# LSTM passes of a graph and expert network: one program without barriers, input splitting on GpSimd

## The chip, the cores and the metric

The kernel runs on one core of one Trainium2 chip. The metric is the device time of one execution in microseconds. Engines are named as in the profile: PE (TensorE, matmul), PEld (its weight loads), DVE (VectorE), ACT (ScalarE), POOL (GpSimd), SP (SyncE, here only DMA issues).

## The reference

Input x is 128 batches x 128 nodes x 128 features in float32. Four residual blocks follow each other, each on the layer-normalised x: graph attention, a mixture of 6 experts, a graph convolution with LSTM, and a mixture of 8 experts with a shared one. The change touches the LSTM of the third block. There `h` is the result of two graph convolutions, and four LSTMs with their own weights run over it, one after the other, on windows of length p = 1, 2, 3, 4:

```
for p in range(1, MAX_SKIP + 1):
    nw = Tv // p
    wins = h[:, :nw * p, :].reshape(Bv * nw, p, Hd)
    last = _lstm_last(Wih[p - 1], Whh[p - 1], bih[p - 1], bhh[p - 1], wins)
    h = h.at[:, arange(nw) * p + (p - 1), :].set(last.reshape(Bv, nw, Hd))
# one step of _lstm_last
    i, f, gg, o = split(x_t @ Wih.T + h @ Whh.T + bias, 4)
    c = sigmoid(f) * c + sigmoid(i) * tanh(gg)
    h = sigmoid(o) * tanh(c)
```

Pass p needs what pass p - 1 wrote, but only of the same batches.

## The kernel before, in words

`build` writes eight stages, each a block in which every engine has its own program; at the end of a block the engines meet. The LSTM is the stage from L1345 to L1547. `Y` holds h for all batches, features on the partitions, and is updated in place.

Each pass p is a block of its own, ahead of which `renew_semaphores` (L129, called at L1365) clears the semaphores and sets a barrier. A pass works through batches in turns of two halves, u = 0 and 1, of `nbc` batches each (4, 8, 8, 16), so that one half is n = 512, 512, 336, 512 columns; there are 16, 8, 8, 4 turns. A turn has p steps j, and the item (turn, j, u) is the unit in all programs, in the order u = 0, u = 1 within each j.

Precision: a float32 product is made of three matmuls (`product`, L250 to L255), for which each operand is split into a high part (a cast to float32r) and a low part (the difference). For an item

- TensorE (L1431 to L1448) waits for the inputs' low part, then multiplies inputs by weights for the active gates (3 at j = 0, 4 after it; a gate is 3 matmuls into a PSUM bank, two sets of four banks for the halves), waits for the low part of the hidden state if j > 0, and multiplies that.
- ScalarE (L1464 to L1479) first waits until the output of the item two before is made, since the gates' tiles are reused; then applies sigmoid or tanh to each gate (L1469), makes the high part of the inputs of the same half's next item (L1462, passes 2 to 4), and takes the tanh of the cell (L1478).
- VectorE (L1505 to L1543) multiplies i by g (L1513 at j = 0, L1515 after it), f by the cell (L1517), adds (L1519), makes the inputs' low part for the next item (L1502; in pass 1 also the high part, L1500), and then the output: at the last step straight into Y (L1542), before it the hidden state (L1534) with its high (L1537) and low part (L1539).
- GpSimd has no program here.

In pass 1 both items' cell tanh and outputs come after both items' gates (`finished`, L1409). There is one pair of input tiles `xs` per half, so the inputs of an item can only be made once TensorE is done with those before. At the head of a pass ScalarE casts the weights (L1458) and VectorE makes their low part (L1495), and both make the first two inputs. All four passes' weights were loaded once, 2 MB, in the stage before (L1233).

Elsewhere, for the rows below: the stage of the six experts has GpSimd making low parts (L1131, L1137), while VectorE works at L1165 (a PSUM bank and an SBUF tile) and L1171 (two SBUF tiles); the stage after the LSTM has GpSimd splitting weights (L1670, L1672).

Of the kernel before, what the change touches and what calls it, by code (L numbers as in the profile page):

```python
# [28 lines left out]
P = 128  # L29
# [83 lines left out]
def build(nc, xT, small, edges, ids, ffn0, lstm, ffn1, out):  # L113
    ctx = ExitStack()
    with ctx:
# [1082 lines left out]
        lstm_sb = take(LSTM_COLS)  # L1198
        at = SKIPS * 8 * D
        bih, bhh = lstm_sb[:, at:at + 4 * SKIPS], lstm_sb[:, at + 4 * SKIPS:at + 8 * SKIPS]  # L1200
        bias_g = take(4 * SKIPS)
        take = carve()
# [9 lines left out]
        with nc.Block() as block:  # L1212
# [18 lines left out]
            @block.sync  # L1231
            def _(sp):
                sp.dma_start(lstm_sb, lstm).then_inc(s_lstm, 16)  # L1233
                with sp.Fori(0, BLOCKS) as j:
                    sp.dma_start(rows_dram.rearrange("(n q p) c -> p n q c", p=P, q=NQ)[:, bass.ds(j, 1)],
                                 fill[:, :, :]).then_inc(s_fill, 16)

            @block.vector
            def _(dve):
# [42 lines left out]
                dve.wait_ge(s_lstm, 16)  # L1282
# [65 lines left out]
        unused = take(SKIPS)  # L1348
        cell = [take(W) for _ in range(2)]
        xs = [[take(W, dt=F32R) for _ in range(2)] for _ in range(2)]  # L1350
        hs = [[take(W, dt=F32R) for _ in range(2)] for _ in range(2)]
        ws = take(2, 2, 4 * D, dt=F32R)
        i_, f_, g_, o_ = range(4)
        for p in range(1, SKIPS + 1):
            nw = P // p
            nbc = {1: 4, 2: 8, 3: 8, 4: 16}[p]
            n = nbc * nw
            turns = B // nbc // 2

            def active(j):  # L1360


                return (i_, g_, o_) if j == 0 else (i_, g_, f_, o_)

            renew_semaphores()  # L1365
            with nc.Block() as block:
                w_high = sem(f"l{p}_w_high")
                w_low = sem(f"l{p}_w_low")
                done = [steps(f"l{p}_done{k}", 2 * p) for k in range(4)]
                ready = [steps(f"l{p}_ready{k}", 2 * p) for k in range(4)]  # L1370
                xs_high = steps(f"l{p}_xs_high", 2 * p)
                xs_low = steps(f"l{p}_xs_low", 2 * p)
                part_ready = steps(f"l{p}_part_ready", 2 * p)
                cell_ready = steps(f"l{p}_cell_ready", 2 * p)
                tcell_ready = steps(f"l{p}_tcell_ready", 2 * p)
                hid_ready = steps(f"l{p}_hid_ready", 2 * p)
                hs_high = steps(f"l{p}_hs_high", 2 * p)
                hs_low = steps(f"l{p}_hs_low", 2 * p)

                def item(it, j, u):
                    return it * (2 * p) + (2 * j + u)

                def late(it, j, u):
                    return it * (2 * (p - 1)) + (2 * (j - 1) + u)

                def early(it, j, u):
                    return it * (2 * (p - 1)) + (2 * j + u)

                def of_gate(k, it, j, u):

                    return late(it, j, u) if k == f_ else item(it, j, u)

                def at_step(it, j, u):

                    return Y3[:, bass.ds((it * 2 + u) * nbc, nbc), j:j + (nw - 1) * p + 1:p]

                def flat(t):
                    return t[:, 0:n]  # L1400

                def by_batch(t):
                    return t[:, 0:n].rearrange("p (a b) -> p a b", a=nbc)

                def following(it, j):

                    return (it, j + 1) if j + 1 < p else (it + 1, 0)

                def finished(u):  # L1409


                    return (u,) if p > 1 else ((), (0, 1))[u]

                def over_items(eng, body):

                    with eng.Fori(0, turns - 1) as it:
                        for j in range(p):
                            for u in range(2):
                                body(it, j, u, True)
                    for j in range(p):  # L1420
                        for u in range(2):
                            body(turns - 1, j, u, j + 1 < p)

                @block.tensor
                def _(pe):
                    for k in range(4):
                        done[k].open(pe)
                    pe.wait_ge(w_high, 1)
                    pe.wait_ge(w_low, 1)

                    def body(it, j, u, more):  # L1431
                        m = item(it, j, u)
                        pe.wait_ge(xs_low.sem, xs_low.done(m))
                        for k in active(j):

                            before = of_gate(k, it, j, u) - 2
                            pe.wait_ge(ready[k].sem, ready[k].done(before))
                            w = slice(k * D, (k + 1) * D)
                            last = product(flat(banks[4 * u + k]), ws[:, 0, 0, w], ws[:, 1, 0, w],
                                           flat(xs[u][0]), flat(xs[u][1]), True, j == 0)  # L1440
                            if j == 0:
                                last.then_inc(done[k].sem, 1)
                        if j > 0:
                            pe.wait_ge(hs_low.sem, hs_low.done(late(it, j, u)))
                            for k in active(j):
                                w = slice(k * D, (k + 1) * D)
                                product(flat(banks[4 * u + k]), ws[:, 0, 1, w], ws[:, 1, 1, w],
                                        flat(hs[u][0]), flat(hs[u][1]), False, True).then_inc(done[k].sem, 1)  # L1448

                    over_items(pe, body)  # L1450

                @block.scalar
                def _(act):
                    for s in ready + [tcell_ready]:
                        s.open(act)
                    for t in range(2):
                        at = lstm_sb[:, ((t * SKIPS + p - 1) * 4) * D:((t * SKIPS + p) * 4) * D]
                        last = nc.scalar.copy(ws[:, 0, t, :], at)  # L1458
                    last.then_inc(w_high, 1)

                    def high(it, j, u):
                        nc.scalar.copy(by_batch(xs[u][0]), at_step(it, j, u)).then_inc(xs_high.sem, 1)  # L1462

                    def body(it, j, u, more):  # L1464
                        m = item(it, j, u)
                        act.wait_ge(hid_ready.sem, hid_ready.done(m - 2))
                        for k in active(j):
                            act.wait_ge(done[k].sem, done[k].done(of_gate(k, it, j, u)))
# [4 lines left out]
                        if more and p > 1:  # L1473
                            high(*following(it, j), u)
# [8 lines left out]
                    if p > 1:  # L1483
                        for u in range(2):
                            high(0, 0, u)
# [961 lines left out]
```

## Time and profile before

| what | value |
|---|---|
| median of 3 runs | 2774.22 us (2773.47 to 2779.99) |
| the profiled execution, its time | 2773.19 us |
| its span | 2771.3 us |
| PE busy | 2302.1 us, 83% |
| DVE busy | 2116.0 us, 76% |
| ACT busy | 1713.6 us, 62% |
| POOL busy | 897.8 us, 32% |
| the LSTM's passes, first matmul to last | 1085.7 to 1176.1, 1183.9 to 1317.4, 1324.6 to 1481.0, 1488.2 to 1646.0 us |

Busy shares are averages over the span. A matmul's shown duration overlaps the next one's, so its rate is read from the distance of two starts. Idle time in a bracket is that of the engine just before the row, with what ended it.

### The profile page before, as it was taken

The page shows a single profiled execution, that of the slowest core. Times are in us where ns is not written, and L with a number is a line of the kernel's source. Part 1 is how long each engine was busy: PE and PEld are TensorE (multiplying, and loading weights), DVE is VectorE, ACT ScalarE, POOL GpSimd, SP SyncE. Part 2 cuts the span into 40 slices and gives each one's busy share as a digit, 9 for nine tenths or more (in the row PEclk, how much of TensorE's full clock was granted, in tenths as well). Part 3 has the DMA queues.
Part 4 walks back from the last instruction along what each step waited for, and adds up shares of the span by engine and source line. Part 5 has one row for each costly group of instructions (what it writes and reads, how often), then busy time and mean ns, then how long its engine had stood idle before and what let it go on. Part 6 is the DMA issues. An engine that isn't in the chain of part 4 may idle for free. (4 is left out here: it accounts for less than half of the span.)

```text
span 2771.3 us, 49358 instructions
## 1 busy us (share of the span) xinstructions
PE 2302.1 (83%) x11756; PEld 1840.5 (66%) x11756; DVE 2116.0 (76%) x4626; ACT 1713.6 (62%) x2956; POOL 897.8 (32%) x792
## 2 busy tenths in 40 slices
PE   3997987799999898789898985727777799999970
PEld 3995964577777697567887763315556577777750
DVE  7666965577777787877787889666666699999968
ACT  1552333688888645877787873413333488888865
POOL 0000000577777400000000003127777456666650
PEclk9997998899999999999999995858788899999985
DMA  3000000344434392000000001001111122222229
GB/s 141 0 0 1 0 19 0 94 114 113 113 113 112 101 224 67 0 0 0 0 0 1 0 1 55 14 15 52 50 52 51 47 76 82 78 83 78 79 63 364
DMA packets 135028, 169.93 MB, mean 61 GB/s; under 512 B 15872, under 2 KB 90624, under 8 KB 133696
## 3 DMA queue, kind: packets, MB, share of 16 engines
q1 hardware_dynamic: 112960, 124.73, 16.2%
q0 software_dynamic: 17408, 36.21, 3.9%
q10 hardware_dynamic: 4608, 8.39, 0.8%
q8 instruction: 22, 0.36, 0.1%
q14 instruction: 30, 0.25, 0.0%
HBM read 104.84 MB, written 64.42 MB: 61 GB/s over the span
## 5 line engine op out<-in xcount | busy, mean ns | idle before, releaser
L253 PE MATMUL bank<-t 128*128 128x512 f32 (+1 forms) x2232 | 911.9, 409 | 95.9 <-DVE t L1502 69.7
L255 PE MATMUL bank<-t 128*128 128x512 f32 (+1 forms) x2232 | 869.0, 389 | 0.0
L254 PE MATMUL bank<-t 128*128 128x512 f32 (+1 forms) x2232 | 868.9, 389 | 0.0
L253 PEld LDWEIGHTS bank<-t 128*128 128x128 f32 x2232 | 432.9, 194 | 238.8 <-issue 92.0
L255 PEld LDWEIGHTS bank<-t 128*128 128x128 f32 x2232 | 431.0, 193 | 85.2
L254 PEld LDWEIGHTS bank<-t 128*128 128x128 f32 x2232 | 433.6, 194 | 65.9
L2073 POOL DMA_INDIRECT outs_scratch<-t x288 | 293.1, 1018 | 214.8 <-DMA outs_scratch<-t 109.7
L1469 ACT ACTIVATE t<-bank,t 128x512 f32<-128x512 f32 (+1 forms) x504 | 295.1, 640 | 89.7 <-PE bank L255 67.2
L1838 POOL DMA_INDIRECT rows_scratch<-t x256 | 258.4, 1009 | 190.3 <-DVE t L1875 108.6
L1137 POOL TENSOR_TENSOR t<-t 128x512 fp32r<-128x512 f32 x192 | 260.9, 1365 | 132.7 <-ACT t L1091 132.7
L1670 POOL CAST t<-t 128x1024 fp32r<-128x1024 f32 x9 | 9.4, 1041 | 761.1 <-DMA t<-ffn_dram 760.8
L1165 DVE SCALAR_TENSOR_TENSOR t<-bank,t 128x512 f32<-128x512 f32 x192 | 143.1, 745 | 110.6 <-PE bank L255 107.6
L2193 ACT ACTIVATE t<-bank,t 128x512 f32<-128x512 f32 x288 | 197.4, 686 | 44.1 <-PE bank L255 43.4
L1131 POOL TENSOR_TENSOR t<-t 128x512 fp32r<-128x512 f32 x32 | 56.6, 1768 | 494.3 <-ACT t L1101 494.3
L2264 DVE TENSOR_TENSOR t<-t 128x512 fp32r<-128x512 f32 x288 | 202.3, 702 | 9.9
L1924 ACT ACTIVATE t<-bank,t 128x512 f32<-128x512 f32 x128 | 88.0, 687 | 195.2 <-PE bank L255 144.9
L234 DVE TENSOR_SCALAR t<-X,MEAN,RSTD 128x128 f32 (+1 forms) x512 | 166.8, 391 | 24.8 <-PE bank L247 12.6
L1171 DVE SCALAR_TENSOR_TENSOR t<-t 128x512 fp32r<-128x512 f32 x192 | 168.0, 875 | 5.3 <-ACT t L1097 1.4
L1084 ACT ACTIVATE t<-bank,t 128x512 f32<-128x512 f32 x192 | 131.7, 686 | 64.3 <-PE bank L255 58.4
L247 PE MATMUL bank<-small_sb,t 128*128 128x128 f32 x512 | 101.9, 334 | 74.9 <-DVE t L234 59.6
L247 PEld LDWEIGHTS bank<-small_sb,t 128*128 128x128 f32 x512 | 68.4, 167 | 95.7 <-issue 40.7
L2262 DVE CAST t<-t 128x512 fp32r<-128x512 f32 x288 | 125.8, 437 | 7.1 <-ACT t L2193 1.4
(253 smaller groups left out, 3946.6 us busy)
## 6 DMA issues: line engine op xcount, KB each, us to landing
t<-mask_scratch SPq DMA_DIRECT2D x192, 256.0 KB, 3.3
rows_scratch<-fill SPq DMA_DIRECT2D x72, 264.0 KB, 5.5
t<-rows_scratch SPq DMA_DIRECT2D x72, 264.0 KB, 2.9
t<-outs_scratch SPq DMA_DIRECT2D x32, 512.0 KB, 10.6
X<-xT_dram SPq DMA_DIRECT2D x8, 1024.0 KB, 14.1
out_dram<-X ACTq DMA_DIRECT2D x32, 256.0 KB, 8.1
t<-ffn_dram SPq DMA_DIRECT2D x9, 512.0 KB, 3.5
outs_scratch<-t POOLq DMA_INDIRECT x288, 2.2
```

Source lines behind the costliest of these rows:

```text
L234: ins = nc.vector.tensor_scalar(dst[:, b * D:(b + 1) * D], X3[:, bass.ds(g * NB + b, 1), :], MEAN[:, bass.ds(g * NB + b, 1)], RSTD[:, bass ...
L247: last = nc.tensor.transpose(banks_[v][:, b * P:(b + 1) * P], src[:, v, b * P:(b + 1) * P], ident)
L253: nc.tensor.matmul(dst, w_low, x_high, start=start, stop=False)
L254: nc.tensor.matmul(dst, w_high, x_low, start=False, stop=False)
L255: return nc.tensor.matmul(dst, w_high, x_high, start=False, stop=stop)
L1137: nc.gpsimd.tensor_tensor(h1s[e % 3][1], h1[:, e % 2, :], h1s[e % 3][0].bitcast(F32), ALU.subtract)\
L1171: nc.vector.scalar_tensor_tensor(h2s[e % 2][1], mixed[:, e % 2, :], 0.0, h2s[e % 2][0].bitcast(F32), ALU.max, ALU.subtract).then_inc(h2_lo ...
L1469: nc.scalar.activation(flat(gates[u][k]), flat(banks[4 * u + k]), ACT.Tanh if k == g_ else ACT.Sigmoid, bias=bias_g[:, (p - 1) * 4 + k:(p ...
L1838: nc.gpsimd.indirect_dma_start(rows_dram, bass.IndirectOffsetOnAxis(ap=at, axis=0), xa[v][:, b, :], None).then_inc(scattered[v], 16)
L2073: nc.gpsimd.indirect_dma_start(outs_dram, bass.IndirectOffsetOnAxis(ap=at, axis=0), yrow[u][:, j, :], None).then_inc(sent[u], 16)
L2193: nc.scalar.activation(gf[k % 2], psU[k][:, :], ACT.Gelu, bias=b1s[u][:, k:k + 1])\
L2264: nc.vector.tensor_tensor(gs[k][1], gf[k % 2], gs[k][0].bitcast(F32), ALU.subtract)\
```

## The change

- One block holds all four passes, with one `renew_semaphores` ahead of it. Each pass has its own semaphores, all allocated at once (class `Phase`). Across a border between passes, engines wait for each other's last items only where a tile, a bank or Y needs it.
- GpSimd gets a program: for each item it makes both parts of the inputs (a cast, a wait for it, a subtraction), once TensorE is done with the input tiles of the item two steps before of the same half. There are two pairs of input tiles per half (`slot`). ScalarE's L1462 and VectorE's L1500 and L1502 are gone.
- The weights of pass 1 are split by ScalarE and VectorE as before, in one instruction each, after the table load. Those of a later pass are loaded by SP (0.5 MB each) during the pass before, and split by GpSimd after the first two steps' inputs of that pass. There are two sets of split weights.
- The loops: the first and the last block of turns are written out, and passes 1 and 3 have two turns in a block. The work of an item on TensorE is the same; on ScalarE and VectorE it is the same less the splitting.

```diff
-        lstm_sb = take(LSTM_COLS)
+        w_raw = take(2, 4 * D)
+        lstm_biases = take(8 * SKIPS)
...
-                sp.dma_start(lstm_sb, lstm).then_inc(s_lstm, 16)
+                sp.dma_start(lstm_biases, lstm[:, SKIPS * 8 * D:LSTM_COLS]).then_inc(s_lstm, 16)
+                sp.dma_start(w_raw, raw_weights(1)).then_inc(s_lstm, 16)
...
-        xs = [[take(W, dt=F32R) for _ in range(2)] for _ in range(2)]
+        xs = [[[take(W, dt=F32R) for _ in range(2)] for _ in range(2)] for _ in range(2)]
-        ws = take(2, 2, 4 * D, dt=F32R)
+        ws = [take(2, 2, 4 * D, dt=F32R) for _ in range(2)]
-        for p in range(1, SKIPS + 1):
-            renew_semaphores()
-            with nc.Block() as block:
...
+                blocks = self.turns // self.unrolled
+                some(0, 0)
+                with eng.Fori(1, blocks - 1) as it:
+                    some(it * self.unrolled, None)
+                some(self.turns - self.unrolled, self.turns - self.unrolled)
...
+        renew_semaphores()
+        phases = [Phase(i, p) for i, p in enumerate(range(1, SKIPS + 1))]
+        with nc.Block() as block:
+            @block.sync
+            def _(sp):
+                for ph in phases[1:]:
+                    sp.wait_ge(phases[ph.index - 1].w_low, 1)
+                    sp.dma_start(w_raw, raw_weights(ph.p)).then_inc(ph.w_loaded, 16)
...
+                    def body(it, j, u, slot, c):
+                        m = ph.item(it, j, u)
+                        if c == 0 and before:
+                            for k in before.active(before.p - 1):
+                                pe.wait_ge(before.ready[k].sem, before.ready[k].done(before.last_of_gate(k, u)))
+                        pe.wait_ge(ph.xs_low.sem, ph.xs_low.done(m))
...
+            @block.gpsimd
+            def _(pool):
...
+                    def split(it, j, u, slot):
+                        m = ph.item(it, j, u)
+                        nc.gpsimd.tensor_copy(ph.by_batch(xs[u][slot][0]), ph.at_step(it, j, u))\
+                            .then_inc(ph.xs_high.sem, 1)
+                        pool.wait_ge(ph.xs_high.sem, ph.xs_high.done(m))
+                        pool.sem_inc(ph.highs_seen, 1)
+                        nc.gpsimd.tensor_tensor(ph.by_batch(xs[u][slot][1]), ph.at_step(it, j, u),
+                                                ph.by_batch(xs[u][slot][0]).bitcast(F32), ALU.subtract)\
+                            .then_inc(ph.xs_low.sem, 1)
+
+                    if before:
+                        pool.wait_ge(before.hid_ready.sem,
+                                     before.hid_ready.done(before.item(before.turns - 2, before.p - 1, 1)))
+                    for c in range(2):
+                        for u in range(2):
+                            if before:
+                                pool.wait_ge(before.done[o_].sem, before.done[o_].done((before.count - 2 + c) * 2 + u))
+                            split(c // ph.p, c % ph.p, u, c)
+                    if ph.index + 1 < len(phases):
+                        after = phases[ph.index + 1]
+                        w = ws[after.index % 2]
+                        pool.wait_ge(after.w_loaded, 16)
+                        nc.gpsimd.tensor_copy(w[:, 0], w_raw).then_inc(after.w_high, 1)
+                        pool.wait_ge(after.w_high, 1)
+                        nc.gpsimd.tensor_tensor(w[:, 1], w_raw, w[:, 0].bitcast(F32), ALU.subtract)\
+                            .then_inc(after.w_low, 1)
+                    if before:
+                        for u in range(2):
+                            pool.wait_ge(before.hid_ready.sem,
+                                         before.hid_ready.done(before.item(before.turns - 1, before.p - 1, u)))
+
+                    def body(it, j, u, slot, c):
+                        if c is None or c + 2 < ph.count:
+                            pool.wait_ge(ph.done[o_].sem, ph.done[o_].done(ph.item(it, j, u)))
+                            split(*ph.two_on(it, j), u, slot)
...
+                nc.scalar.activation(unused, bias_g[:, 0:1], ACT.Sigmoid)
+                nc.scalar.copy(ws[0][:, 0], w_raw).then_inc(phases[0].w_high, 1)
...
-                        if more and p > 1:
-                            high(*following(it, j), u)
...
-                        if more:
-                            if p == 1:
-                                dve.wait_ge(done[o_].sem, done[o_].done(m))
-                            low(*following(it, j), u)
```

## Rows read from the trace of the kernel before

**Rows 1.** Waits of PE in the LSTM: us in total, times, longest.
```profile
PE bank L253 <- DVE t L1502: 69.7, 53, 7.8
```
**Rows 2.** Timeline of PE: start, duration (us), [idle before, what ended it]; passes 2, 3.
```profile
1183.90 0.79 PE L253 MATMUL bank<-t 128*128 128x512 f32 x1 [7.80 <-DVE t L1502]
...
1324.61 0.64 PE L253 MATMUL bank<-t 128*128 128x336 f32 x1 [7.20 <-DVE t L1502]
```
**Rows 3.** Busy time by window: stretch, length, each engine (instructions), granted clock, DMA.
```profile
1183.00:1187.00 4.00, 3.10 (x7) 2.48 (x8) 1.36 (x3) 0.88 (x3) 0.00 (x0) 0.50 0.00 0
```
**Rows 4.** Timeline of PE in passes 2 (to 1254), 3 (1401 to 1425) and 4.
```profile
1237.01 0.49 PE L253 MATMUL bank<-t 128*128 128x512 f32 x1 [0.22 <-DVE t L1502]
...
1251.14 0.39 PE L253 MATMUL bank<-t 128*128 128x512 f32 x1
1251.37 0.39 PE L254 MATMUL bank<-t 128*128 128x512 f32 x1
...
1253.56 0.49 PE L253 MATMUL bank<-t 128*128 128x512 f32 x1 [0.22 <-DVE t L1502]
...
1401.12 0.32 PE L253 MATMUL bank<-t 128*128 128x336 f32 x1
...
1401.27 0.32 PE L254 MATMUL bank<-t 128*128 128x336 f32 x1
...
1405.15 0.41 PE L253 MATMUL bank<-t 128*128 128x336 f32 x1 [0.65 <-DVE t L1502]
...
1424.70 0.42 PE L253 MATMUL bank<-t 128*128 128x336 f32 x1 [0.65 <-DVE t L1502]
...
1531.54 0.49 PE L253 MATMUL bank<-t 128*128 128x512 f32 x1 [1.08 <-DVE t L1502]
...
1570.78 0.49 PE L253 MATMUL bank<-t 128*128 128x512 f32 x1 [1.07 <-DVE t L1502]
```
**Rows 5.** Timeline of ACT, head of pass 1 and two of its turns.
```profile
1083.22 1.28 ACT L1482 ACT_TABLE_LOAD   x1
...
1100.57 3.58 ACT L1469 ACTIVATE t<-bank,t 128x512 f32<-128x512 f32 x6 [1.04 <-DVE t L1542]
1104.00 1.19 ACT L1478 ACTIVATE t<-t 128x512 f32<-128x512 f32 x2
1106.22 3.58 ACT L1469 ACTIVATE t<-bank,t 128x512 f32<-128x512 f32 x6 [1.04 <-DVE t L1542]
```
**Rows 6.** Timeline of POOL and DVE in the stage of the six experts.
```profile
653.52 1.29 POOL L1137 TENSOR_TENSOR t<-t 128x512 fp32r<-128x512 f32 x1 [1.41 <-ACT t L1091]
...
653.62 0.75 DVE L1165 SCALAR_TENSOR_TENSOR t<-bank,t 128x512 f32<-128x512 f32 x1 [0.86 <-PE bank L255]
...
654.49 0.87 DVE L1171 SCALAR_TENSOR_TENSOR t<-t 128x512 fp32r<-128x512 f32 x1
...
661.37 0.67 DVE L1171 SCALAR_TENSOR_TENSOR t<-t 128x512 fp32r<-128x512 f32 x1
...
661.37 1.83 POOL L1131 TENSOR_TENSOR t<-t 128x512 fp32r<-128x512 f32 x1
```
**Rows 7.** Groups of POOL by form: xcount, busy us, mean ns, idle before us.
```profile
L1672 POOL TENSOR_TENSOR t<-t 128x1024 fp32r<-128x1024 f32 x9 | 21.1, 2343 | 0.7
L1670 POOL CAST t<-t 128x1024 fp32r<-128x1024 f32 x9 | 9.4, 1041 | 761.1 <-DMA t<-ffn_dram 760.8
```
**Rows 8.** Timeline of DVE and ACT at the end of a turn of pass 2.
```profile
1251.38 0.69 DVE L1517 TENSOR_TENSOR t<-t 128x512 f32<-128x512 f32 x1
...
1252.11 0.69 DVE L1519 TENSOR_TENSOR t<-t 128x512 f32<-128x512 f32 x1
...
1252.83 0.63 ACT L1478 ACTIVATE t<-t 128x512 f32<-128x512 f32 x1 [0.26 <-DVE t L1519]
...
1253.37 1.83 ACT L1469 ACTIVATE t<-bank,t 128x512 f32<-128x512 f32 x3
```
**Rows 9.** Groups of DVE by form in pass 4 (1488 to 1647).
```profile
L1502 DVE TENSOR_TENSOR t<-t 128x512 fp32r<-128x512 f32 x32 | 34.3, 1076 | 11.6 <-ACT t L1462 11.6
```

More of the change, by code:

```diff
@@ L1511, in body @@
                         if j == 0:
[L1512 to L1513 removed]
+                            dve.wait_ge(ph.tcell_ready.sem, ph.tcell_ready.done(m - 2))
+                            nc.vector.tensor_tensor(cl, i, g, ALU.mult).then_inc(ph.cell_ready.sem, 1)
                         else:
                             nc.vector.tensor_tensor(i, i, g, ALU.mult)
[L1516 removed]
@@ L1517, in body @@
-                            nc.vector.tensor_tensor(c, f, c, ALU.mult).then_inc(part_ready.sem, 1)
-                            dve.wait_ge(part_ready.sem, part_ready.done(late(it, j, u)))
-                            nc.vector.tensor_tensor(c, c, i, ALU.add).then_inc(cell_ready.sem, 1)
-                        if more:
-                            if p == 1:
-                                dve.wait_ge(done[o_].sem, done[o_].done(m))
-                            low(*following(it, j), u)
-                        for w in finished(u):
-                            output(it, j, w)
@@ L1527, in output @@
-                    def output(it, j, u):
-                        m = item(it, j, u)
-                        o, g = flat(gates[u][o_]), flat(gates[u][g_])
-                        dve.wait_ge(ready[o_].sem, ready[o_].done(m))
-                        dve.wait_ge(tcell_ready.sem, tcell_ready.done(m))
-                        if j < p - 1:
-                            e = early(it, j, u)
-                            nc.vector.tensor_tensor(o, o, g, ALU.mult).then_inc(hid_ready.sem, 1)
-                            dve.wait_ge(hid_ready.sem, hid_ready.done(m))
-                            nc.vector.tensor_copy(flat(hs[u][0]), o).then_inc(hs_high.sem, 1)
-                            dve.wait_ge(hs_high.sem, hs_high.done(e))
-                            nc.vector.tensor_tensor(flat(hs[u][1]), o, flat(hs[u][0]).bitcast(F32), ALU.subtract)\
-                                .then_inc(hs_low.sem, 1)
-                        else:
-                            nc.vector.tensor_tensor(at_step(it, j, u), by_batch(gates[u][o_]), by_batch(gates[u][g_]),
-                                                    ALU.mult).then_inc(hid_ready.sem, 1)
@@ L1545, in _ @@
-                    for u in range(2):
-                        low(0, 0, u)
-                    over_items(dve, body)
+                            dve.wait_ge(ph.ready[f_].sem, ph.ready[f_].done(ph.late(it, j, u)))
+                            nc.vector.tensor_tensor(cl, f, cl, ALU.mult).then_inc(ph.part_ready.sem, 1)
+                            dve.wait_ge(ph.part_ready.sem, ph.part_ready.done(ph.late(it, j, u)))
+                            nc.vector.tensor_tensor(cl, cl, i, ALU.add).then_inc(ph.cell_ready.sem, 1)
@@ L1550, in build @@
+                        for v in ph.finished(u):
+                            output(it, j, v)
+                    ph.over_items(dve, body)
         free()
```

253 lines of the change are left out of this document (135 added, 118 removed).

## The prediction, made before the changed kernel was run

> **What bounds the kernel now.** The page's busy shares come first: TensorE is the busiest engine and GpSimd works a third of the span. These are averages over eight stages, and the change touches one, the LSTM, so I read only that stage; there GpSimd does nothing at all. TensorE's waits [rows 1] name one line for all of its idle time: L1502, VectorE's low part of the inputs, 69.7 us in 53 waits. TensorE's timeline at the starts of the passes [rows 2] shows the largest: 7.80 us ahead of pass 2 and 7.20 ahead of pass 3 (and the same ahead of pass 4), where the engines drain, pass a barrier, make weights and inputs anew, and only then multiply. After such a gap the clock stands at its lower level, 1.2 GHz [rows 3]: 7 matmuls in 3.10 us, 0.44 each instead of 0.23.
>
> Inside a pass the unit is a turn: both halves, all p steps. TensorE's waits recur at the same place in each [rows 4], so the distance of two like rows is the period: 16.55 us in pass 2 (8 turns), 19.55 in pass 3 (8), 39.24 in pass 4 (4). In pass 1 (16 turns) it is ScalarE's gates that recur, after 5.65 us: six take 3.58 us, and the next turn's wait 1.04 us for VectorE's L1542 [rows 5]. The other passes are paced by TensorE plus its waits. Its matmuls start 0.227 us apart, and 0.153 in pass 3 with 336 columns [rows 4]: 66 are 15.0 of the 16.55, 114 are 17.5 of 19.55, 162 are 36.8 of 39.24. So the change can win at most 1.55 x 8 + 2.05 x 8 + 2.44 x 4 = 39 us in passes 2 to 4, some 12 in pass 1 (below), and 22.2 us of gaps.
>
> **What it adds: a second user of VectorE's port.** All of VectorE's operands in the LSTM are in SBUF. The expert stage of the same kernel has GpSimd subtracting while VectorE works, and its rows are as clear as one can wish [rows 6]. VectorE's L1171 (two SBUF operands, 0.67 us alone) started at 654.49 while a GpSimd subtraction ran until 654.81; it took 0.87 and ended at 655.36, 0.55 after it. At 661.37 both started together: VectorE took 0.67 and ended at 662.04, GpSimd took 1.83 instead of 1.29 and ended at 663.20, 1.16 later. L1165, which reads a PSUM bank, began at 653.62 under the same GpSimd instruction and kept its 0.75. So one waits for the whole of the other, both ways: VectorE holds 0.55 us per 512-column operation, GpSimd 1.16 for a subtraction. Its cast of 1024 columns took 1.04 and such a subtraction 2.34 [rows 7]; a 512-column cast is then some 0.57 (estimate: half, and a start), of which 0.45 is holding.
>
> The Trainium skill, "SBUF — State Buffer", section "Who interferes with whom", says that copies and casts of VectorE in a 2-port mode take part in this too. By it L1537 collides, as I let it below; if it did not, each stall would be up to 0.45 us shorter.
>
> The sum of holdings per turn is already near the period. Pass 2: VectorE 14 operations of 0.55 and 2 casts of 0.3, 8.3 us; GpSimd 4 x 1.61 = 6.4; together 14.7 of 16.55. Pass 1: 4 x 0.55 + 3.2 = 5.4 of 5.65. Pass 3 (by columns VectorE 0.37, GpSimd about 1.2 a pair): 17.3 of 19.55. Pass 4: 34 of 39.24.
>
> **Part 1, inputs on GpSimd.** I walk one turn of pass 2. Zero is TensorE's start of a new turn, 1251.14 [rows 4]; the others see the item before it end some 0.2 us later. Three GpSimd pairs come due within 4.3 us, because the two items of step 0 are only 2.04 us long: A at 0.2, B at 2.2, C at 4.3. What now stands there is in [rows 8]. A's cast holds to 0.8, the f multiply ends at 1.4 (now 0.9), A's subtraction 2.5, the add 3.1 (now 1.66), its tanh 3.7, so the next gates begin 1.4 us later than now (2.23). Then B's cast 3.5, its subtraction 4.9, the output 5.5, C's cast 5.9, the i multiply of step 0 6.5, C's subtraction 7.6, the hidden state 8.2, its cast 8.6, its low part 9.35. TensorE, freed of the wait on inputs, stands ready for that at 6.8: it stalls 2.55 us where now it stalls 1.55. **+1.0 x 8 = +8**. In later steps of a turn an item lasts 5.45 us, the hidden state has 8.2 us to come in, and the delays are covered; were that cover gone, each item would cost up to 1.6.
>
> Pass 3, same walk with 0.37 and 0.85: stall 2.6 instead of 2.05, **+4.5**. Pass 4 reads every fourth element, which for VectorE makes 0.69 into 1.076 us [rows 8, 9]. What it does to GpSimd no row shows; bounds are nothing (stall 2.55, +0.5 in all) and the same factor (pairs of 2.9 us, stall 5.0, +10). I take the middle, since the other engine does pay, **+5.5**.
>
> Pass 1: without the splits the output follows its tanh at once, 3.44 + 0.6 + 0.69 + 0.1 = 4.9 a turn, -12 us. With GpSimd the walk settles at 5.42: each subtraction meets one output. **-3.5**.
>
> ScalarE loses its cast and VectorE its subtraction; in these walks neither was on the path but through L1502, so beyond the above nothing.
>
> **Part 2, no barriers.** Removed: 22.2 us of gaps, and about 2 of low clock (3.10 us at half speed lose 1.5, of which the first turns' shorter waits now give back half): **-24**. Given back: at the start of pass 2 ScalarE is still a turn behind, its gates start at 5.8 instead of 3.7, +2; the weights of the next pass, 3.4 us on GpSimd [rows 7] behind pair A, hold VectorE once for up to 2.2, +1.5 in passes 2 and 3 each, in pass 1 beside ScalarE's bound; +3.5 with some lateness of the pairs behind them. The weights' DMA is 0.5 MB on an SP queue that has nothing else in this stage: nothing, or 3 to 5 us once if pass 1's third turn has to wait for it. On the stage before, SP's first load shrinks to a quarter: nothing. The sigmoid table now loads ahead of the first weights, 1.28 us [rows 5] and a small activation, and VectorE's one subtraction of them meets GpSimd's first pairs: +1.5.
>
> **Sum:** -3.5 + 8 + 4.5 + 5.5 - 24 + 2 + 3.5 + 1.5 = **-2.5**. The profiled execution took 2773.19 us (span 2771.3), 1.0 below the median shown. Forecast 2771, no change that can be measured: a measurement of this kernel can tell about 0.3%, 8.3 us.
>
> **The rivals.**
> A, the forecast: collisions give back what the barriers cost, 2763 to 2782. For it: [rows 6], and holdings near 90% of the period. Chance 0.44.
> B, collisions half as dear, because GpSimd's work falls where VectorE's chain waits for ScalarE anyway (0.63 us for each tanh, [rows 8]): stalls 1.4, 1.9 and 2 us in passes 2 to 4, pass 1 at 5.1. That is -1, -1, -2 and -9, and -17 for part 2: 2743. Against it: three pairs in a row just where those waits are shortest. Chance 0.26.
> C, no collisions that reach TensorE: passes at 15.0, 18.2 (there VectorE's own chain binds), 37 and 4.9: -12 - 11 - 9 - 12 - 17, 2712. Only if [rows 6] did not carry over. Chance 0.05.
> D, slower: GpSimd's strided reads. A pair then costs 2.9 us in pass 4 and 2.1 in pass 3, and three of them stand ahead of the hidden state: stalls of 5.0 and 4.1 us, +10 and +16, with +8 and -3.5 less 17: 2787, and 2796 if pass 1 too ends near 6.0, where a subtraction just beats each output. It passes 2782 once pairs exceed about 2.9 us in pass 4 and 1.7 in pass 3. Chance 0.25.
> The Trainium skill, "GPSIMD Engine Reference", section "Performance pitfalls for Q7 kernels", says that GpSimd's reads with a step over 8 bytes cost about half more per element. Passes 3 (12 bytes) and 4 (16) would both be met, with pairs of about 2 and 3 us as estimates; no row here shows it, and it speaks for D.
>
> **How the numbers follow.** Range 2743 to 2796: it holds A and D and half of B's spread; left out are C and the rest of B. Faster by over 0.3%: B, C and 0.07 of A, 0.38. Slower: D and 0.03 of A, 0.28. Within: 0.34.
>
> **What would show it.** Right: VectorE operations of the LSTM with means of 0.8 to 1.0 us instead of 0.69, GpSimd subtractions over 1.29; TensorE's idle naming L1539's counterpart (low part of the hidden state) and not the inputs; no gap over 3 us between passes, and the clock at its full level there; periods near 5.4, 17.55, 20.1 and 40.6. Wrong: VectorE's means unchanged (C); periods of passes 2 to 4 below the present ones (B); pairs well over 2 us in pass 3 (D); or TensorE waiting for the inputs, which I cost at nothing since they are made two steps ahead.

## The result, and the profile after

The changed kernel takes 2833.19 us (median of 4 runs, 2825.70 to 2833.70), the kernel before 2774.13 (4 runs): ratio 1.0201, 95% interval 1.0184 to 1.0218. It is 1.8 to 2.2% slower, outside the range given (2743 to 2796). The profiled execution took 2832.96 us, its span is 2831.2.

First the borders of the passes. TensorE's timeline of the changed kernel at its first matmuls of passes 2, 3 and 4 (start, duration, and in brackets the idle time before):

```profile
1179.02 0.77 PE L253 MATMUL bank<-t 128*128 128x512 f32 x1 [2.15 <-ACTq L77]
...
1335.07 0.39 PE L253 MATMUL bank<-t 128*128 128x336 f32 x1 [3.20 <-ACTq L77]
...
1523.43 0.66 PE L253 MATMUL bank<-t 128*128 128x512 f32 x1 [4.17 <-ACTq L77]
```

They answer to [rows 2]: 7.80 and 7.20 us twice became 2.15, 3.20 and 4.17, 12.7 less in all. L77 is where an engine opens a semaphore (sets its starting count); ScalarE opens those of the new pass only once it is through with the old one. The five openings take it 0.3 us; what is late is their place in its order, behind its last tanh, which waits for VectorE.

Then the passes, with the view of busy time by window (length; busy time and instructions of PE, PEld, DVE, ACT, POOL; granted clock; DMA):

```profile
1085.72:1176.87 91.15, 75.94 (x288) 53.23 (x288) 62.54 (x61) 71.60 (x124) 84.23 (x65) 0.98 0.04 12
1179.02:1331.87 152.85, 132.06 (x528) 104.66 (x528) 113.42 (x127) 88.48 (x144) 87.20 (x70) 0.93 0.01 4
1335.07:1519.27 184.20, 151.20 (x912) 142.58 (x912) 146.65 (x221) 99.15 (x221) 93.64 (x96) 0.98 0.00 1
1523.43:1707.49 184.06, 160.20 (x648) 124.98 (x648) 152.67 (x158) 90.39 (x151) 84.39 (x56) 0.95 0.00 1
...
1575.60:1579.60 4.00, 3.98 (x10) 3.13 (x10) 3.23 (x3) 2.62 (x5) 3.60 (x3) 0.50 0.01 4
```

Before they were 90.4, 133.5, 156.4 and 157.8 us long (table ahead). So the passes are longer by 0.8, 19.4, 27.8 and 26.3, together 74.3; less 12.7 that is 61.6. The span grew by 59.9. The time is lost inside the passes, while GpSimd is busy for 84 to 94 us in each. The last row is a part of it: after a stall the clock stands at its lower level (0.50, as in [rows 3]), 10 matmuls in 3.98 us.

What TensorE waits for between 1080 and 1720 us (us in total, times, longest):

```profile
PE bank L253 <- DVE t L1585: 49.7, 45, 3.1
PE bank L253 <- POOL t L1503: 24.1, 31, 3.0
PE bank L253 <- ACT t L1553: 18.9, 10, 3.7
PE bank L253 <- ACTq L77: 9.5, 3, 4.2
```

[rows 1] named the inputs' low part; now the low part of the hidden state (L1585, the old L1539) leads. VectorE's operations by form in pass 4 (xcount, busy, mean ns, idle before):

```profile
L1585 DVE TENSOR_TENSOR t<-t 128x512 fp32r<-128x512 f32 x24 | 33.2, 1383 | 0.8
L1603 DVE TENSOR_TENSOR t<-t 128x512 f32<-128x512 f32 x23 | 22.4, 974 | 0.0
L1583 DVE CAST t<-t 128x512 fp32r<-128x512 f32 x24 | 22.3, 929 | 0.8
```

The same three took 0.69, 0.69 and 0.43 us before. And one item in the middle of a turn of pass 4, all engines (start, duration; PE's pipelined matmuls left out):

```profile
1600.78 0.69 DVE L1605 TENSOR_TENSOR t<-t 128x512 f32<-128x512 f32 x1
1601.50 0.63 ACT L1559 ACTIVATE t<-t 128x512 f32<-128x512 f32 x1 [3.37 <-DVE t L1605]
...
1602.24 0.69 DVE L1580 TENSOR_TENSOR t<-t 128x512 f32<-128x512 f32 x1 [0.77 <-ACT t L1559]
...
1602.83 1.10 POOL L1499 CAST t<-t 128x512 fp32r x1 [4.30 <-PE bank L255]
1602.96 1.26 DVE L1583 CAST t<-t 128x512 fp32r<-128x512 f32 x1
...
1604.12 1.54 POOL L1503 TENSOR_TENSOR t<-t 128x512 fp32r<-128x512 f32 x1 [0.18 <-POOL t L1499]
1604.26 1.95 DVE L1585 TENSOR_TENSOR t<-t 128x512 fp32r<-128x512 f32 x1
...
1606.13 0.68 DVE L1601 TENSOR_TENSOR t<-t 128x512 f32<-128x512 f32 x1
1606.26 0.50 PE L253 MATMUL bank<-t 128*128 128x512 f32 x1 [0.91 <-DVE t L1585]
1606.73 0.68 DVE L1603 TENSOR_TENSOR t<-t 128x512 f32<-128x512 f32 x1
1607.44 0.69 DVE L1605 TENSOR_TENSOR t<-t 128x512 f32<-128x512 f32 x1
```

GpSimd reads the next inputs, and VectorE's cast and subtraction stand behind it: 1.26 and 1.95 us instead of 0.43 and 0.69. From one add (L1605) to the next it is 6.66 us. VectorE is idle in that time only for the 0.77 us of the tanh. TensorE needs 24 x 0.227 = 5.45 for such an item [rows 4], so it waits, here 0.91. My theory from here on (call it the loop): VectorE's own programme for one item, in order and with its turn-around through ScalarE's tanh, is what paces passes 3 and 4 and half of pass 2; each hold (a stretch in which GpSimd reads and VectorE stands behind it) adds to each item. The forecast's view, that the later items of a turn hide the holds, is called the cover.

### The profile page after: what moved, and what is told of

Its sections match the earlier page's. It is cut to its first block and busy times, and to the rows that moved or that the text cites. A ratio compares the mean times of both kernels' runs of the same rounds, so it can differ in the third digit from the quotient of the medians.

```text
span 2831.2 us, 49181 instructions
## 1 busy us (share of the span) xinstructions
PE 2319.0 (82%) x11756; PEld 1843.5 (65%) x11756; DVE 2155.4 (76%) x4443; ACT 1622.5 (57%) x2834; POOL 1262.2 (45%) x1086
## 5 line engine op out<-in xcount | busy, mean ns | idle before, releaser
L1499 POOL CAST t<-t 128x512 fp32r (+3 forms) x144 | 150.0, 1041 | 351.6 <-PE bank L255 216.6
L1553 ACT ACTIVATE t<-bank,t 128x512 f32<-128x512 f32 (+1 forms) x504 | 284.5, 635 | 36.9 <-PE bank L255 19.9
L1559 ACT ACTIVATE t<-t 128x512 f32<-128x512 f32 (+1 forms) x144 | 82.6, 589 | 232.8 <-DVE t L1605 185.4
L1503 POOL TENSOR_TENSOR t<-t 128x512 fp32r<-128x512 f32 (+1 forms) x144 | 203.0, 1410 | 26.1 <-POOL t L1499 26.1
L234 DVE TENSOR_SCALAR t<-X,MEAN,RSTD 128x128 f32 (+1 forms) x512 | 166.6, 390 | 24.9 <-PE bank L247 12.7
```

Source lines behind the costliest of these rows:

```text
L234: ins = nc.vector.tensor_scalar(dst[:, b * D:(b + 1) * D], X3[:, bass.ds(g * NB + b, 1), :], MEAN[:, bass.ds(g * NB + b, 1)], RSTD[:, bass ...
L1503: nc.gpsimd.tensor_tensor(ph.by_batch(xs[u][slot][1]), ph.at_step(it, j, u), ph.by_batch(xs[u][slot][0]).bitcast(F32), ALU.subtract)\
L1553: nc.scalar.activation(ph.flat(gates[u][k]), ph.flat(banks[4 * u + k]), ACT.Tanh if k == g_ else ACT.Sigmoid, bias=bias_g[:, at:at + 1])\
```

## The experiments

The LSTM's length below runs from TensorE's first matmul in it to its last end; gaps are the three borders. Times of the kernel before, on the same chip, stand beside each. The kernel before, the changed one, e3_own and e8_behind are medians of four or more runs (the kernel before of the last two rows is a single one), e7_own_blocks of two; the others ran once. Pass 1 was 3.8 to 5.0 us shorter in e1_opens, e6_unit and e10_nolow than in the changed kernel, though its work is the same in all four, so a difference of 4 us in one pass is no finding by itself.

| kernel | time us | before | LSTM us | passes 1 to 4 | gaps |
|---|---|---|---|---|---|
| before | 2774.1 | | 560.3 | 90.4, 133.5, 156.4, 157.8 | 7.8, 7.2, 7.2 |
| changed | 2833.2 | 2774.1 | 621.8 | 91.2, 152.9, 184.2, 184.1 | 2.2, 3.2, 4.2 |
| e1_opens | 2832.2 | 2780.4 | 613.7 | 86.2, 150.5, 187.6, 187.4 | 2.3, 0, 0 |
| e2_writes | 2720.1 | 2780.4 | 509.6 | 80.9, 124.4, 149.1, 148.4 | 3.8, 1.7, 1.5 |
| e3_own | 2737.8 | 2780.4 | 519.6 | 80.9, 127.8, 155.5, 152.9 | 2.8, 0, 0 |
| e4_blocks | 2842.9 | 2780.4 | 629.3 | 91.1, 151.1, 183.2, 185.8 | 6.6, 5.5, 6.0 |
| e5_sub | 2779.3 | 2776.3 | 570.9 | 102.5, 141.6, 166.4, 157.4 | 3.4, 0, 0 |
| e6_unit | 2808.0 | 2776.3 | 584.2 | 87.4, 149.6, 173.9, 165.2 | 2.9, 1.8, 3.4 |
| e7_own_blocks | 2746.6 | 2776.3 | 531.5 | 80.9, 127.2, 153.1, 154.1 | 8.5, 3.8, 4.0 |
| e8_behind | 2761.2 | 2776.3 | 552.5 | 80.8, 136.3, 170.4, 162.9 | 2.4, 0, 0 |
| e9_double | 2958.0 | 2774.2 | 746.7 | 134.5, 174.3, 219.2, 211.9 | 2.2, 2.8, 1.8 |
| e10_nolow | 2773.2 | 2774.2 | 559.8 | 87.3, 134.8, 162.0, 164.8 | 2.8, 3.3, 4.8 |

**e1_opens**: every engine opens the semaphores of all passes ahead of the first.

```diff
-                for ph in phases:
-                    before = phases[ph.index - 1] if ph.index else None
-                    for s in ph.ready + [ph.tcell_ready]:
-                        s.open(act)
+                for ph in phases:
+                    for s in ph.ready + [ph.tcell_ready]:
+                        s.open(act)
```

> The changed kernel, but every engine opens the semaphores of all four passes at the head of the block instead of at the head of each pass (TensorE waited 2.15, 3.20 and 4.17 us at the borders for ScalarE's opening). Theory 1 (the loss inside the passes is GpSimd and VectorE locking each other out, and the opening only costs at the borders): 6 to 11 us less than 2833, about 2824; passes stay at 91, 153, 184, 184 us. Theory 2 (the loss comes from how one program is put together: late openings, order of the waits, unrolled code): much of the 60 us comes back, 2780 to 2800.

The borders fell from 9.5 us to 2.3, the LSTM from 621.8 to 613.7, but it began 2.5 us later (1088.2), and passes 3 and 4 grew by 6.7. The four passes together are 611.7 us, 612.3 in the changed kernel. So the openings did stand in the gaps; they are no part of the 74 us. The time is 51.8 us over the kernel before beside it, where the changed kernel's is 59.1 over.

**e2_writes**: GpSimd fills both parts of the inputs with constants and reads nothing. The inputs' share of the gates is left out of the computation.

```diff
-                        nc.gpsimd.tensor_copy(ph.by_batch(xs[u][slot][0]), ph.at_step(it, j, u))\
+                        nc.gpsimd.memset(ph.flat(xs[u][slot][0]).bitcast(F32), 0.5)\
...
-                        nc.gpsimd.tensor_tensor(ph.by_batch(xs[u][slot][1]), ph.at_step(it, j, u),
-                                                ph.by_batch(xs[u][slot][0]).bitcast(F32), ALU.subtract)\
+                        nc.gpsimd.memset(ph.flat(xs[u][slot][1]).bitcast(F32), 0.0)\
```

(The edit has one more semaphore increment ahead of the first memset, not shown; so has e6_unit's ahead of the cast.)

> The changed kernel with GpSimd's cast and subtraction of the inputs each replaced by a memset of the same tile, so that GpSimd keeps its place, waits and signals but reads nothing from SBUF (the inputs' contribution is left out: a constant takes their place). Theory 1: VectorE's two-operand instructions go back to 0.69 and 0.51 us, the passes to about 78, 122, 147 and 150 us, the kernel to about 2716. Theory 2: the passes stay within 5 us of 91, 153, 184, 184.

The LSTM falls by 112 us with the same programme, handshakes and writes. VectorE's operations by form in pass 4:

```profile
L1583 DVE TENSOR_TENSOR t<-t 128x512 fp32r<-128x512 f32 x24 | 16.6, 692 | 0.8
...
L1601 DVE TENSOR_TENSOR t<-t 128x512 f32<-128x512 f32 x24 | 16.6, 691 | 0.0
```

They are back at 0.69. It is GpSimd's reads that hold VectorE's two-input operations, and not its writes. The memsets are also shorter (0.53 us each, where the cast and the subtraction take 1.10 and 1.53 or more in pass 4), and TensorE's waits for L1503 fall from 24.1 to 5.7 us, so the 112 us are the price of the holds and of GpSimd's own lateness together. Pass 4 is at TensorE's own rate here: 648 x 0.227 = 147.1 of 148.4 us.

**e3_own**: one block, openings at the head, two pairs of input tiles per half, but the inputs are split by ScalarE and VectorE as before, only two steps ahead; GpSimd splits the next weights alone.

```diff
+                        later = two_later(ph, it, j, u, c)
+                        if later and later[0].index:
+                            high(*later, slot)
                         for v in ph.finished(u):
                             act.wait_ge(ph.cell_ready.sem, ph.cell_ready.done(ph.item(it, j, v)))
...
+                        if later and not (ph.index == 0):
+                            low(*later, slot)
                         for v in ph.finished(u):
                             output(it, j, v)
```

> One program without barriers and inputs made two steps ahead, but by the engines that made them before: ScalarE casts, VectorE subtracts (in pass 1 VectorE does both, after its outputs); openings at the head; GpSimd only splits the next weights. Theory 1: passes near TensorE's or ScalarE's rate, some 82, 124, 147, 150 us, gaps at the borders under 2 us, the kernel at about 2718, 55 below the kernel before. Theory 2: above 2780. If ScalarE's cast or VectorE's subtraction turns out to be on the serial path itself, 2730 to 2760.

2737.79 us (median of 4, 2732.45 to 2740.12), ratio to the kernel before 0.985 (0.9834 to 0.9867): 1.5% faster than before and the fastest kernel here that computes all. It is 20 us over what I expected, inside the band that I gave for a cast or subtraction that is itself on the path: passes 2 to 4 are 3.4, 6.4 and 4.5 us longer than in e2_writes. VectorE in the same stretch of a turn of pass 4:

```profile
1543.40 0.69 DVE L1605 TENSOR_TENSOR t<-t 128x512 f32<-128x512 f32 x1
1544.01 1.08 DVE L1569 TENSOR_TENSOR t<-t 128x512 fp32r<-128x512 f32 x1
...
1545.00 0.68 DVE L1580 TENSOR_TENSOR t<-t 128x512 f32<-128x512 f32 x1
...
1548.11 0.69 DVE L1605 TENSOR_TENSOR t<-t 128x512 f32<-128x512 f32 x1
```

The subtraction of the inputs (L1569, 1.08 us) stands where VectorE would idle for the tanh anyway, and an item takes 4.71 us here, under TensorE's 5.45; the adds that follow are 5.44 apart, TensorE's pace. VectorE does more work and is through earlier.

**e4_blocks** and **e7_own_blocks**: the changed kernel and e3_own, with a block (drain, barrier) for each pass again.

```diff
-        with nc.Block() as block:
+        for now in phases:
+            with nc.Block() as block:
```

> The changed kernel with a block, and so a barrier, for each pass again; GpSimd still makes the inputs two steps ahead and the next weights. Theory 1: the passes stay at 91, 153, 184, 184 us and the gaps grow from 9.5 to 15 to 22 us in all: 2838 to 2848. Theory 2: most of the loss goes, 2780 to 2800.

> e3_own with a block, and so a barrier, for each pass; inputs two steps ahead, also across the barriers. It tells apart what e3_own gains by the missing barriers and by the inputs' lead. Passes as in e3_own (81, 128, 156, 153); gaps of 4 to 5 us each instead of 2.8, 0 and 0: 10 to 12 us above e3_own. If the inputs' lead gives nothing and all of the gain is the barriers: passes back at 90, 134, 156, 158.

The LSTM grows by 7.5 us in the one and 11.9 in the other (e7: 2746.6 us, ratio 0.9899, 0.988 to 0.9919). So merging the blocks is worth 8 to 12 us for three borders. The gaps are 22.2 us before, 16.2 in e7 (barriers, with the weights and inputs made ahead of them and the openings at the head) and 2.8 in e3: making things ahead is worth 6 us of gaps, and the barrier with its drain and refill the other 13.

**e5_sub**: ScalarE makes the high part two steps ahead, GpSimd only the subtraction; all openings are at the head.

```diff
-                        nc.gpsimd.tensor_copy(ph.by_batch(xs[u][slot][0]), ph.at_step(it, j, u))\
-                            .then_inc(ph.xs_high.sem, 1)
+                        pool.wait_ge(q.xs_high.sem, q.xs_high.done(q.item(it, j, u)))
```

> One program as e3_own, but ScalarE casts the inputs and GpSimd only subtracts, so that half of GpSimd's instructions are gone. Theory 1 in its sharper form (VectorE's work for an item and the tanh it waits for are one serial loop of 4.6 us in pass 4, 3.4 in pass 3, and each GpSimd read that meets it is added to it): items of pass 4 at about 5.9 us instead of 6.65 (TensorE needs 5.45), passes at about 97 (ScalarE has two casts more per turn), 140, 173, 168 us. If what matters is only whether GpSimd is in the handing on at all (its latency, its semaphores), passes 2 to 4 stay at 153, 184, 184.

Passes 3 and 4 fall by 17.8 and 26.7 us to 166.4 and 157.4 (expected 173 and 168), pass 1 grows by 11 (there ScalarE has no room for the cast). VectorE in pass 4, one item:

```profile
1602.97 1.19 DVE L1591 TENSOR_TENSOR t<-t 128x512 f32<-128x512 f32 x1 [0.77 <-ACT t L1569]
...
1608.05 1.37 DVE L1591 TENSOR_TENSOR t<-t 128x512 f32<-128x512 f32 x1 [0.77 <-ACT t L1569]
```

GpSimd's subtraction runs from 1601.86 to 1603.61, and 0.77 us of it fall into VectorE's wait for the tanh. So with one hold an item is 5.08 us and not the 5.9 expected, and fits under 5.45. Two holds do not.

**e6_unit**: GpSimd reads elements that lie side by side instead of every p-th. The inputs are other elements of the same batches.

```diff
-        ph.at_step(it, j, u)
+        ph.packed(it, j, u)
```

> The changed kernel, but GpSimd reads the first columns of the same batches with unit stride in place of every p-th one (wrong inputs for the LSTM, the same number of elements). It tells how much of the loss is GpSimd's strided reading. If strides cost: casts of 512 columns fall from 1.10 to 0.60 us, subtractions in pass 4 from 1.53 to 1.27; pass 1 stays at 91, the others fall to about 146, 176, 168 us. If they don't: all four stay within 3 us.

Passes 3 and 4 shorten by 10.3 and 18.9 us, pass 2 by 3.3 and pass 1, where nothing is strided either way, by 3.8. A pair of GpSimd in pass 4 that VectorE hardly hinders:

```profile
1624.26 0.61 POOL L1503 CAST t<-t 128x512 fp32r x1 [3.83 <-PE bank L255]
1625.05 1.30 POOL L1507 TENSOR_TENSOR t<-t 128x512 fp32r<-128x512 f32 x1 [0.18 <-POOL t L1503]
```

In the changed kernel it is 1.10 and 1.54 (at 1602.83, above). So a step of 16 bytes costs 0.7 us a pair: it makes the cast 80% longer and the subtraction about a fifth. The Trainium skill, "GPSIMD Engine Reference", section "Performance pitfalls for Q7 kernels", has about half more for steps over 8 bytes; the two operations here lie on either side of that. The strides are some 29 of the 54 us lost in passes 3 and 4, and 19 of the 26 in pass 4 alone. They are not all of it: at unit stride an item of pass 4 still takes 5.9 us (adds at 1616.33 and 1622.21) against 5.45, and pass 3 is still 17.5 us longer than before.

**e8_behind**: e3_own with ScalarE's cast behind its tanh and VectorE's subtraction behind its output, so that no item waits for the next ones' inputs.

```diff
-                        if later and not (ph.index == 0):
-                            low(*later, slot)
                         for v in ph.finished(u):
                             output(it, j, v)
+                        if later:
+                            low(*later, slot)
```

> e3_own with ScalarE's cast behind its tanh and VectorE's subtraction behind its output, in passes 2 to 4, since with two steps of lead neither is urgent. If they delay the hidden state at the start of a turn: passes 3 and 4 fall from 156 and 153 to about 150 and 149 us, 8 to 12 us below e3_own. If ScalarE's next gates are what suffers (the cast then stands ahead of them): the same or up to 8 us more.

2761.22 us (median of 4), ratio 0.9954 (0.9937 to 0.9971): 23 us over e3_own, where I had expected a gain or at most 8 more. By the ratios it is 29 us, and the LSTM is 32.9 us longer. ScalarE in pass 4:

```profile
1563.99 0.63 ACT L1545 ACTIVATE t<-t 128x512 f32<-128x512 f32 x1 [1.01 <-DVE t L1605]
1564.53 1.09 ACT L1528 CAST t<-t 128x512 fp32r x1
1565.52 1.84 ACT L1539 ACTIVATE t<-bank,t 128x512 f32<-128x512 f32 x3
```

It idles 1.01 us ahead of the tanh and then makes the gates wait for the cast. VectorE likewise idles 0.77 us for each tanh and subtracts later. The same two instructions, put behind the wait instead of into it, lengthen both engines' loops. Both were moved at once, so what each of them costs was not separated.

**e9_double** and **e10_nolow** test the loop from both sides: the changed kernel with the inputs' subtraction made twice, and without the low part of the hidden state (left out; TensorE multiplies by zeros in its place).

```diff
+                        nc.gpsimd.tensor_tensor(ph.by_batch(xs[u][slot][1]), ph.at_step(it, j, u),
+                                                ph.by_batch(xs[u][slot][0]).bitcast(F32), ALU.subtract)\
+                            .then_inc(ph.xs_once.sem, 1)
```

> The changed kernel with GpSimd's subtraction of the inputs made twice (the same values), to see how much of each further hold reaches the time. Theory L (VectorE's own programme is as long as an item of TensorE in every step, so each hold of the port adds to every item): one more unblocked subtraction per item, 1.29 us x 32 items in pass 2, about 0.85 x 48 in pass 3, 1.53 x 32 in pass 4, all of it: passes near 194, 225 and 233 us, and pass 1 near 125; some +150 us in all. Theory C (my forecast: holds count only ahead of the hidden state of each turn's first step, later steps cover them): three of the holds once a turn, +31, +20 and +18 in passes 2 to 4, so near 184, 204 and 202.

```diff
-                            nc.vector.tensor_copy(ph.flat(hs[u][0]), o).then_inc(ph.hs_high.sem, 1)
-                            dve.wait_ge(ph.hs_high.sem, ph.hs_high.done(e))
-                            nc.vector.tensor_tensor(ph.flat(hs[u][1]), o, ph.flat(hs[u][0]).bitcast(F32), ALU.subtract)\
-                                .then_inc(ph.hs_low.sem, 1)
+                            nc.vector.tensor_copy(ph.flat(hs[u][0]), o).then_inc(ph.hs_low.sem, 1)
```

> The changed kernel without the low part of the hidden state (left out of the computation; TensorE multiplies by a tile of zeros in its place, with as many matmuls). One VectorE operation less per hidden state, whose mean is 1.11, 0.90 and 1.38 us in passes 2, 3 and 4 of the changed kernel; 16, 32 and 24 of them. Theory L (VectorE's programme paces every item): all of it comes off, -18, -29 and -33 us, passes near 135, 155 and 151. Theory C (only the first step of a turn is on the path): once a turn, -9, -7 and -5.5: near 144, 177 and 179. Pass 1 has no hidden state: 91 by either.

e10_nolow: passes 2 to 4 shorten by 18.1, 22.2 and 19.3 us. The loop said 18, 29 and 33, the forecast's cover 9, 7 and 5.5. In passes 3 and 4 the cover is refuted. (Pass 2 says little here: in the changed kernel the clock falls in five of its eight turns, in e10_nolow in the first alone; see below.) The loop is right until another engine binds, which VectorE's rows of pass 4 show:

```profile
1555.96 1.18 DVE L1582 TENSOR_TENSOR t<-t 128x512 f32<-128x512 f32 x1 [0.77 <-ACT t L1559]
...
1557.18 0.43 DVE L1585 CAST t<-t 128x512 fp32r<-128x512 f32 x1
...
1557.83 0.69 DVE L1600 TENSOR_TENSOR t<-t 128x512 f32<-128x512 f32 x1 [0.22 <-ACT t L1553]
```

Now it waits 0.22 us for ScalarE's gates, and items are 5.44 us apart (L1582 at 1550.52 and 1555.96): TensorE's own pace. The kernel is then as fast as before the change, with an operation of VectorE fewer than it.

e9_double: passes 1 to 4 grow by 43.3, 21.4, 35.0 and 27.8 us. The loop said 34, 41, 41 and 49, the cover 31, 20 and 18 for passes 2 to 4. Pass 3 comes near the loop, pass 2 is below both, pass 4 between them. As a test between the two it is inconclusive. In pass 1 another engine binds: GpSimd is busy for 123.0 of the 134.5 us, and TensorE waits 50.2 us for its second subtraction. The granted clock is lower too, 0.84 to 0.91 in the four passes, where the changed kernel has 0.93 to 0.98. The rows of its pass 4 show one reason why the second subtraction costs less than its length:

```profile
1715.62 1.59 DVE L1611 TENSOR_TENSOR t<-t 128x512 f32<-128x512 f32 x1
...
1716.84 1.79 POOL L1504 TENSOR_TENSOR t<-t 128x512 fp32r<-128x512 f32 x1 [0.18 <-POOL t L1500]
...
1717.98 1.20 DVE L1586 TENSOR_TENSOR t<-t 128x512 f32<-128x512 f32 x1 [0.77 <-ACT t L1565]
```

L1504 runs from 1716.84 to 1718.63, and for 0.77 us of it VectorE waits for the tanh anyway. Only what VectorE wants the port for counts. How much of the difference this makes was not separated.

## Why the prediction was wrong

**The step that failed**: "In later steps of a turn an item lasts 5.45 us, the hidden state has 8.2 us to come in, and the delays are covered." That is the latency of one hidden state, and it does have the room. What has none in passes 3 and 4 is VectorE's throughput. The end of pass 4 of the changed kernel shows it, where GpSimd has made its last inputs and VectorE works off what is left:

```profile
1686.01 1.53 POOL L1503 TENSOR_TENSOR t<-t 128x512 fp32r<-128x512 f32 x1 [0.18 <-POOL t L1499]
...
1689.33 0.69 DVE L1605 TENSOR_TENSOR t<-t 128x512 f32<-128x512 f32 x1
...
1693.91 0.69 DVE L1605 TENSOR_TENSOR t<-t 128x512 f32<-128x512 f32 x1
```

VectorE's programme for an item takes 4.58 us without GpSimd, and the pair adds 2.07 to make 6.65. By the prediction's own prices, 0.45 for a cast's hold and 1.16 for a subtraction's, it was 4.58 + 1.61 = 6.19, already over 5.45. I walked one turn's start and then took the period of the rest as given.

The "were that cover gone, each item would cost up to 1.6" that stands behind it comes near in total: 1.2 us (6.65 less 5.45) x 24 items of pass 4 are 29 us, the pass grew by 26.3; in pass 3 VectorE's item is 4.55 us against TensorE's 24 x 0.153 = 3.67, and 0.88 x 32 is 28, it grew by 27.8. The terms of +4.5 and +5.5 stood for these. The totals agree better than their parts, and that is luck. Between the adds inside a turn of pass 4 most distances are 6.6 us, but the last is 6.0 and the first of turns 2 to 4 7.9; in pass 3 the first two of a turn are 4.3 to 5.6, most often 4.55, and the third is about 3.9. The step over to the next turn grew as well, from 12.05 to 13.74 us in pass 4 and by 1 us a turn in pass 3. A part of pass 4's size is also the price of a strided pair: I took the middle between nothing and 2.9 us, and measured was 2.8, of which e6_unit gives 18.9 us back.

**Pass 2** is another matter. There only one step in two has a hidden state ahead of it, the two adds of a turn stay 5.4 us apart as before (6.0 in the first), and the walk of the turn's start was about right. What it left out is the clock. Two turns that follow each other, by window:

```profile
1239.86:1257.21 17.35, 15.26 (x68) 12.31 (x66) 13.36 (x16) 10.49 (x19) 10.21 (x8) 1.00 0.00 0
1257.21:1277.30 20.09, 17.09 (x68) 13.37 (x67) 14.19 (x17) 11.84 (x20) 10.17 (x8) 0.92 0.00 0
```

The three turns at the full clock take 17.1 to 17.4 us, where the forecast had 17.55 and the kernel before 16.55. The five in which the granted clock is at its lower level for a stretch take 19.0 to 21.9. In the second of the two shown TensorE's matmuls are 1.8 us longer, and it waits 0.8 us more for ScalarE's gates. Eight turns at 17.4 would be some 6 us over before, for the +8 of the forecast; the other 13 of the 19.4 us lie in the turns with the lower clock (the first of them also holds the split of the next weights, 3.9 us of GpSimd). Why some turns lose it and others with the same stall of 2.1 us do not is open.

**The comparison that misled** was that of holdings, 14.7 of 16.55 us. It added the two engines' busy times and left out what VectorE cannot use: 0.77 us of each item waiting for the tanh, and the gap of 0.18 between GpSimd's two parts.

**Pass 1**: period 5.69 and not 5.42, +0.8 and not -3.5. The prediction has ScalarE's gates and VectorE's outputs in its walk; what paces the pass is GpSimd itself, which does nothing between its instructions but wait 0.18 us for its own cast:

```profile
1129.07 1.07 POOL L1499 CAST t<-t 128x512 fp32r x1
...
1131.78 1.09 POOL L1499 CAST t<-t 128x512 fp32r x1
1133.05 1.78 POOL L1503 TENSOR_TENSOR t<-t 128x512 fp32r<-128x512 f32 x1 [0.18 <-POOL t L1499]
1134.76 1.08 POOL L1499 CAST t<-t 128x512 fp32r x1
```

Its two pairs of a turn take 2.71 and 2.98 us, together 5.69, while ScalarE idles 1.07 us a turn. In e1_opens, e6_unit and e10_nolow both pairs take 2.71, and the period is the 5.42 that was forecast. What decides between the two patterns is open.

**No barriers**: the gaps shrank by 12.7 us, and I had taken off all 22.2. What was late next was the opening of semaphores, a step that I had not costed (9.5 us of waits, of which e1_opens takes 7.3 away). And the clock that I took to be won back was lost elsewhere: TensorE's 2376 matmuls show 519.4 us of busy time in the four passes, 496.5 before and 486.3 in e2_writes. The row at 1575.60 above is one of the places: TensorE has just waited 2.85 us for L1503, and the clock is at 0.50.

**Weights and table**: the first matmul of pass 1 starts at 1085.72, 1085.73 before, so +1.5 was nothing. The weights' DMA kept nobody waiting.

**The rivals**: D was right in its price, a pair in pass 4 is 1.10 + 0.18 + 1.54 = 2.8 us where it said 2.9, and that the strides are dear (29 us by e6_unit). But it too counted a turn's start alone, and ends 46 us short, 37 at its upper figure. B and C fall with the means of 0.8 to 1.4 us. Of the signs that I named for the forecast the means, GpSimd's subtractions over 1.29 and L1585 in TensorE's waits were there, and they tell little. Others spoke against it: gaps of 3.20 and 4.17 us with the clock at 0.50, periods of 21 to 25 us in pass 3 and 44 to 48 in pass 4, and TensorE waiting 24.1 us for the inputs (L1503), which I had at nothing since they are made two steps ahead: 15.2 us of it in pass 1, and 8.8 in pass 4, once near the start of each turn but the first.

## What to carry to other kernels

Before work goes to another engine, write down each in-order engine's programme for one item with its turn-arounds, and compare its length, holds included, with the bound engine's item; a sum of busy times or one latency is not that comparison. Extra work belongs where the engine waits anyway: the same two instructions cost 10 us of the LSTM inside the waits for the tanh (e3_own against e2_writes, 519.6 and 509.6) and 33 more behind them. The engine that takes the work needs the same comparison: in pass 1 GpSimd's two pairs are as long as the turn. Of a change with several parts, try the parts: here the tiles made two steps ahead and the merged passes win 1.5%, and giving the inputs to GpSimd takes 3.5% away.

## What the hardware showed beyond that

VectorE's cast to float32r waits for the port as its two-input operations do (0.43 us alone, 1.26 beside GpSimd), while GpSimd's writes alone leave VectorE's two-input operations at 0.69. They do hold the cast: in e2_writes only two casts of 512 columns meet a memset (at 1178.16 and 1452.50), and these take 0.67 and 0.70 us. The holding of reads works in both directions: GpSimd's subtraction of 1.28 us at unit stride takes 1.5 when VectorE is in. The Trainium skill, "SBUF — State Buffer", section "Who interferes with whom", says that a VectorE operation with two SBUF inputs meets GpSimd instructions that read SBUF and not those that only write it, and that casts are among the operations that can take the shared ports. The traces of the changed kernel and of e2_writes agree. An eight-byte step did not slow GpSimd: in pass 2 its fastest cast takes 0.73 us (0.60 in pass 1, 1.10 at 16 bytes) and its subtraction can take 1.29 to 1.32, as in pass 1.
